# Keys of a block written in runs of 32, and the causal mask added on VectorE instead of TensorE

**Profiler page.** The page is one execution under the profiler, slowest core; times in us unless marked ns, Lnnn a source line. Parts: engine busy times, 40 slices in busy tenths (PEclk is TensorE's granted clock), DMA queues, the critical chain, the costliest instruction groups (busy, mean ns, idle before and its releaser), DMA issues.

```text
span 1083.1 us, 16532 instructions
## 1 busy us (share of the span) xinstructions
PE 966.8 (89%) x4528; PEld 760.1 (70%) x4528; DVE 801.8 (74%) x1022; ACT 643.2 (59%) x1053; POOL 741.3 (68%) x574
## 2 busy tenths in 40 slices
PE   3898899999999999899999999999999998766773
PEld 2777678777877777777877787777777776544553
DVE  6777576868677776777686858776777768979885
ACT  3257664777467755776477746775677646546332
POOL 5446676876866685867687686768586766556765
PEclk9989999999999999999999999999999999989897
DMA  5036551555146542665156514653366517333201
GB/s 189 1 84 159 140 145 37 139 160 150 44 114 171 138 96 64 169 153 138 40 143 161 142 44 120 169 144 86 74 166 154 129 45 205 107 87 83 58 20 59
DMA packets 152521, 122.52 MB, mean 113 GB/s; under 512 B 33584, under 2 KB 132144, under 8 KB 152496
## 3 DMA queue, kind: packets, MB, share of 16 engines
q1 hardware_dynamic: 152496, 122.23, 43.9%
HBM read 44.43 MB, written 2.23 MB: 43 GB/s over the span
## 4 chain that ended last, share of the span: by engine, by line
POOL 38%; issue 33%; DVE 11%; PE 11%; DMA 3%; SPq 2%; ACT 2%; POOLq 1%; DVEq 0%; ACTq 0%
POOL pT L862 22%; POOL rope_a L857 6%; POOL oT_lo L867 4%; POOL wqkv_lo L846 3%; PE ps_s L575 3%; PE ps_r L632 2%; POOL wo_lo L850 2%; DVE rounded L1054 2%; SPq L470 1%; DVE prob L1014 1%; DVE neg_max L1010 1%; DVE stats L935 1%; PE ps_s L661 1%; PE ps_s L600 1%; DMA pT<-prob 1%
## 5 line engine op out<-in xcount | busy, mean ns | idle before, releaser
L862 POOL TENSOR_TENSOR pT<-pT,pT_hi 128x512 fp32r<-128x512 f32 x288 | 389.0, 1373 | 179.6 <-ACT pT_hi L764 178.6
L754 ACT ACTIVATE prob<-ps_s,neg_max 128x128 f32<-128x128 f32 (+7 forms) x256 | 325.0, 1318 | 102.1 <-DVE neg_max L1010 84.0
L764 ACT CAST pT_hi<-pT 128x512 fp32r<-128x512 f32 x288 | 171.9, 619 | 149.9 <-PE ps_o L619 119.2
L1014 DVE STREAM_TRANSPOSE prob<-prob 128x768 f32<-128x768 f32 (+4 forms) x192 | 184.4, 969 | 67.6 <-ACT prob L754 67.0
L1010 DVE TENSOR_REDUCE neg_max<-ps_s 128x2 f32<-128x256 f32 (+5 forms) x192 | 177.8, 942 | 37.4 <-PE ps_s L604 36.7
L600 PE MATMUL ps_s<-kT_hi,qT_hi 128*128 128x512 f32 (+3 forms) x384 | 145.7, 379 | 24.3 <-ACT prob L754 19.7
L617 PE MATMUL ps_o<-pT_hi,v_hi 128*128 128x512 f32 x288 | 126.1, 438 | 28.9 <-DVE o_sb L1029 19.3
L867 POOL TENSOR_TENSOR oT_lo<-o_sb,oT_hi 128x512 fp32r<-128x512 f32 x64 | 90.3, 1411 | 79.3 <-ACT oT_hi L770 79.3
L602 PE MATMUL ps_s<-kT_hi,qT_lo 128*128 128x512 f32 (+3 forms) x384 | 134.3, 350 | 0.0
L601 PE MATMUL ps_s<-kT_lo,qT_hi 128*128 128x512 f32 (+3 forms) x384 | 134.3, 350 | 0.0
L575 PE MATMUL ps_s<-xT_hi,wqkv_hi 128*128 128x512 f32 x384 | 124.6, 406 | 0.0
(11 more groups left out here) (95 smaller groups left out, 1627.5 us busy)
## 6 DMA issues: line engine op xcount, KB each, us to landing
pT<-prob SPq DMA_DIRECT2D x192, 128.0 KB, 2.7
pT<-prob SPq DMA_DIRECT2D x192, 96.0 KB, 2.4
inv_b<-inverses SPq DMA_DIRECT2D x64, 256.0 KB, 3.6
pT<-prob SPq DMA_DIRECT2D x128, 112.0 KB, 2.5
pT<-prob SPq DMA_DIRECT2D x128, 80.0 KB, 2.2
stage<-in_L_attn_wq_dram SPq DMA_DIRECT2D x32, 256.0 KB, 3.0
stage<-in_L_attn_wo_dram SPq DMA_DIRECT2D x64, 128.0 KB, 2.6
pT<-prob SPq DMA_DIRECT2D x64, 64.0 KB, 2.1
```

Of the source, the lines that this page charges most:

```text
L754: nc.scalar.activation(to[:, i], src, ACT.Exp, bias=neg_max[:, c:c + 1], accum_out=row_sum[:, c:c + 1]).then_inc(exp_done, 1)
L764: nc.scalar.copy(by_quad(pT_hi[:, b % HI_BUFS, :]), pT_block(b).bitcast(F32)).then_inc(pT_hi_done, 1)
L862: nc.gpsimd.tensor_tensor(block, block.bitcast(F32), by_quad(pT_hi[:, b % HI_BUFS, :]).bitcast(F32), ALU.subtract).then_inc(pT_lo_done, 1)
L1014: nc.vector.transpose(prob_unit(u), prob_unit(u)).then_inc(prob_turned, 1)
```

**Starting point.**

| | before |
|---|---|
| median of three runs | 1083.26 us |
| the profiled execution, its span | 1084.87 us, 1083.1 us |
| TensorE busy, 4,528 matmuls | 966.8 us (89%) |
| VectorE busy | 801.8 us (74%) |
| GpSimd busy | 741.3 us (68%) |
| ScalarE busy | 643.2 us (59%) |
| mask matmuls (L604), 256 | 60.3 us in the records |
| exponentials (L754), 256, with their reads of the sums | 325.0 us |
| maxima (L1010), 192 | 177.8 us |
| scaling of the output (L1029), 64 | 68.3 us |
| TensorE idle until an exponential freed a bank (L600 after L754) | 19.7 us, 19 times |
| TensorE idle until the output was scaled (L617 after L1029) | 19.3 us, 16 times |
| DMA of the inverses to DRAM and back, 64 each, median to landing | 2.2 us, 3.6 us |

**Reference program.**

```python
scores = jnp.einsum('bhqd,bhkd->bhqk', xq_t, k_t) / jnp.sqrt(jnp.float32(HEAD_DIM))
mask = jnp.where(q_idx[None, :] > q_idx[:, None], -jnp.inf, 0.0).astype(scores.dtype)
scores = scores + mask[None, None, :, :]
attn = jax.nn.softmax(scores.astype(jnp.float32), axis=-1).astype(xq_t.dtype)
out = jnp.einsum('bhqk,bhkd->bhqd', attn, v_t)
out = out.transpose(0, 2, 1, 3).reshape(bsz, seq_len, N_HEADS * HEAD_DIM)
x = x + _layernorm(out @ wo, axis=-1)
x = x + _layernorm(ffn(_layernorm(x, axis=-1)), axis=-1)   # ffn: x and weight rounded to a grid of 15 levels
```

**Patch.** The exponential of a block of 128 keys is written so that run c holds keys 32c to 32c+31, not keys c, c+4, c+8 and so on. Partition 4k+c then gets key 32c+k, so the copy of V before its transposes puts V's keys into the same order. The inverse row sums are stored in DRAM by head and then by query. The causal mask is added by a VectorE pass over the newest 128 keys in the bank, and the 256 matmuls are gone. The lists of stages of every engine are in another order (shown by TensorE's and VectorE's of the loop).

```diff
     ("TensorE", "body"): """
-        S7 P5 O1 O2 U1 W0 O3 S8 S9 O4 S10 S11 O5 W1 O6 S12 S13 W2 S14 O7 O8 O9 S15 S16 S17 O10 O11 W3 O12
-        O13 O14 S18 S19 P0' O15 O16 S20 S21 O17 S22 O18 O19 O20 S23 P1' O21 W4 O22 O23 O24 P2' O25 O26 O27
-        P3' O28 S0' U0' O29 O30 O31 W5 S1' S2' O32 S3' P4' O33 O34 O35 W6 S4' S5' O0' W7 S6'""",
+        U1 O0 S7 O1 O2 S8 S9 S10 W0 O3 O4 O5 S11 S12 W1 O6 S13 S14 O7 W2 O8 O9 S15 S16 S17 O10 O11 W3 S18
+        O12 O13 O14 S19 P0' O15 O16 O17 S20 S21 O18 O19 O20 S22 P1' S23 O21 O22 W4 O23 O24 O25 P2' O26 O27
+        P3' O28 O29 U0' O30 S0' O31 W5 S1' P4' S2' O32 W6 S3' O33 O34 O35 S4' S5' P5' W7 S6'""",
...
     ("VectorE", "body"): """
-        R1 S6 S7 C3 C4 P5 D6 R2 R3 O1 C5 D7 V1 S8 W0 S9 D8 D9 S10 S11 O2 W1 D10 D11 S12 W2 R4 S13 S14 D12
-        D13 O3 S15 S16 D14 D15 S17 R5 D16 D17 S18 S19 O4 D18 P0' R6 S20 D19 W3 S21 S22 D20 D21 O5 S23 P1'
-        D22 D23 R7 C0' W4 P2' C1' O6 C2' P3' V0' S0' S1' D0' W5 S2' S3' D1' R0' D2' D3' P4' O7 S4' W6 S5'
-        D4' O0' D5' W7""",
+        R1 R2 S6 V1 O0 S7 C5 D6 D7 S8 S9 O1 R3 D8 D9 S10 W0 S11 O2 D10 D11 W1 R4 S12 S13 D12 W2 S14 O3 D13
+        D14 S15 S16 S17 D15 R5 D16 S18 S19 O4 D17 D18 D19 P0' S20 O5 S21 S22 D20 D21 W3 R6 S23 D22 P1' R7
+        D23 C0' P2' O6 C1' W4 C2' P3' V0' S0' S1' W5 C3' D0' D1' P4' S2' S3' D2' O7 S4' D3' C4' S5' R0' W6
+        D4' P5' D5' W7""",
...
@@ -337,6 +337,7 @@
         qkT_hi_done = sem("qkT_hi_done")
         qkT_lo_done = sem("qkT_lo_done")
         scores_done = sem("scores_done")
+        masked = sem("masked")
         max_done = sem("max_done")
         exp_done = sem("exp_done")
         prob_turned = sem("prob_turned")
@@ -472,8 +473,8 @@
             def save_inverse(G, t):
                 held(inv_loaded[t % 2], 16 * upto(HALF_TILES, G, t // 2))
                 sp.wait_ge(inv_done, upto(TILES, G, t + 1))
-                dst = inverses[t % 2].rearrange("(q h) -> q h", h=REP)
-                sp.dma_start(dst, row_inv[:, columns_of(t)]).then_inc(inv_saved[t % 2], 16)
+                dst = inverses[t % 2].rearrange("(h q) -> q h", h=REP)
+                sp.dma_start(dst, row_inv[:, columns_of(t)], allow_slow_non_contiguous=True).then_inc(inv_saved[t % 2], 16)
 
             def load_inverse(G, t):
                 held(inv_saved[t % 2], 16 * upto(HALF_TILES, G, t // 2 + 1))
@@ -587,8 +588,6 @@
             def score(banks, g, u, nxt):
                 t, h0, heads = UNITS[u]
                 s = wait_bank(banks, g, "S", u)
-                if first_step(g) and u == 0:
-                    pe.wait_ge(const_made, 3)
                 if h0 == 0:
                     pe.wait_ge(qkT_lo_done, upto(PAIRS, g + nxt, 3 * (t // 4) + 3))
                 q_rows = slice(t * P, (t + 1) * P)
@@ -599,10 +598,7 @@
                         to = ps_s[:, s, at + c0:at + c1]
                         nc.tensor.matmul(to, qT_hi[:, h, q_rows], kT_hi[:, c0:c1], start=True, stop=False)
                         nc.tensor.matmul(to, qT_hi[:, h, q_rows], kT_lo[:, c0:c1], start=False, stop=False)
-                        nc.tensor.matmul(to, qT_lo[:, h, q_rows], kT_hi[:, c0:c1], start=False, stop=c1 < width)
-
-                    last = nc.tensor.matmul(ps_s[:, s, at + t * P:at + width], eye_b[:, 0, :], causal_b[:, :],
-                                            start=False, stop=True)
+                        last = nc.tensor.matmul(to, qT_lo[:, h, q_rows], kT_hi[:, c0:c1], start=False, stop=True)
                 last.then_inc(scores_done, 1)
 
             def values(g, b, nxt):
@@ -721,7 +717,9 @@
                 n = 3 * half + 2
                 act.wait_ge(proj_done, upto(PAIRS, g + nxt, n + 1))
                 act.wait_ge(qkT_lo_done, upto(PAIRS, g + nxt, n - 1))
-                nc.scalar.copy(rope_a[:, n % 2, HALF:2 * HALF], ps_s[:, banks["P", n][0], BANK:2 * BANK]).then_inc(vT_copied, 1)
+                to = rope_a[:, n % 2, HALF:2 * HALF].rearrange("d (i k c) -> d i k c", i=KT, c=QUADS)
+                src = ps_s[:, banks["P", n][0], BANK:2 * BANK].rearrange("d (i c k) -> d i k c", i=KT, c=QUADS)
+                nc.scalar.copy(to, src).then_inc(vT_copied, 1)
 
             def copy_v(banks, g, half, nxt):
                 G = g + nxt
@@ -746,11 +744,11 @@
                     act.wait_ge(inv_done, upto(TILES, G, t - 3))
                 act.wait_ge(turned_placed[u % PROB_BUFS], SAVED * upto(TURNS, G, u // PROB_BUFS))
                 act.wait_ge(max_done, NU * G + u + 1)
-                to = prob_unit(u).rearrange("p (c h j k) -> p h j k c", c=QUADS, h=heads, k=QUAD)
+                to = prob_unit(u).rearrange("p (c h j k) -> p h j c k", c=QUADS, h=heads, k=QUAD)
                 for i in range(heads):
                     c = (REP * t + h0 + i) % 16
                     at = i * apart(u) + scores_at(t)
-                    src = ps_s[:, s, at:at + (t + 1) * P].rearrange("p (j k c) -> p j k c", c=QUADS, k=QUAD)
+                    src = ps_s[:, s, at:at + (t + 1) * P].rearrange("p (j c k) -> p j c k", c=QUADS, k=QUAD)
                     nc.scalar.activation(to[:, i], src, ACT.Exp, bias=neg_max[:, c:c + 1],
                                          accum_out=row_sum[:, c:c + 1]).then_inc(exp_done, 1)
 
@@ -1005,8 +1003,13 @@
                 c = (REP * t + h0) % 16
                 if heads > 1:
                     src = bank[:, 0:heads * apart(u)].rearrange("p (h k) -> p h k", h=heads)[:, :, 0:(t + 1) * P]
+                    newest = src[:, :, t * P:(t + 1) * P]
+                    mask = causal_b[:, :].rearrange("p (a k) -> p a k", a=1).to_broadcast([P, heads, P])
                 else:
                     src = bank[:, scores_at(t):scores_at(t) + (t + 1) * P]
+                    newest, mask = src[:, t * P:(t + 1) * P], causal_b[:, :]
+                nc.vector.tensor_tensor(newest, newest, mask, ALU.add).then_inc(masked, 1)
+                dve.wait_ge(masked, NU * (g + nxt) + u + 1)
                 nc.vector.tensor_reduce(neg_max[:, c:c + heads], src, AX.X, ALU.max, negate=True).then_inc(max_done, 1)
 
             def turn(g, u, nxt):
@@ -1024,10 +1027,10 @@
                 dve.wait_ge(inv_loaded[t % 2], 16 * upto(HALF_TILES, G, t // 2 + 1))
                 dve.wait_ge(oT_lo_done, upto(TILES, G, t))
                 dve.wait_ge(pv_done, upto(NB, G, FIRST_BLOCK[t + 1]))
-                src = ps_o[:, t % OUT_BANKS, :].rearrange("p (a h q) -> p h a q", a=QUADS, h=REP)
-                inv = inv_b[:, t % INV_BUFS, :].rearrange("p (a q h) -> p h a q", a=QUADS, h=REP)
-                nc.vector.tensor_tensor(o_sb[:, :].rearrange("p (h a q) -> p h a q", a=QUADS, h=REP), src, inv,
-                                        ALU.mult).then_inc(o_scaled, 1)
+                to = o_sb[:, :].rearrange("p (h a q) -> p a h q", a=QUADS, h=REP)
+                src = ps_o[:, t % OUT_BANKS, :].rearrange("p (a h q) -> p a h q", a=QUADS, h=REP)
+                inv = inv_b[:, t % INV_BUFS, :].rearrange("p (h a q) -> p a h q", a=QUADS, h=REP)
+                nc.vector.tensor_tensor(to, src, inv, ALU.mult).then_inc(o_scaled, 1)
 
             def add_y(banks, g, t, nxt):
                 if first_step(g) or not isinstance(g, int):
```

More of the change, by code:

```diff
@@ L79 @@
     ("TensorE", "first"): """
-        N0' N1' N2' N3' N4' N5' P0' N6' P1' N7' P2' P3' S0' U0' S1' S2' S3' P4' S4' S5' O0' S6'""",
+        N0' N1' N2' N3' N4' N5' P0' N6' P1' N7' P2' P3' S0' U0' S1' P4' S2' S3' S4' S5' P5' S6'""",
     ("TensorE", "body"): """
-        S7 P5 O1 O2 U1 W0 O3 S8 S9 O4 S10 S11 O5 W1 O6 S12 S13 W2 S14 O7 O8 O9 S15 S16 S17 O10 O11 W3 O12
-        O13 O14 S18 S19 P0' O15 O16 S20 S21 O17 S22 O18 O19 O20 S23 P1' O21 W4 O22 O23 O24 P2' O25 O26 O27
-        P3' O28 S0' U0' O29 O30 O31 W5 S1' S2' O32 S3' P4' O33 O34 O35 W6 S4' S5' O0' W7 S6'""",
+        U1 O0 S7 O1 O2 S8 S9 S10 W0 O3 O4 O5 S11 S12 W1 O6 S13 S14 O7 W2 O8 O9 S15 S16 S17 O10 O11 W3 S18
@@ L85 @@
+        O12 O13 O14 S19 P0' O15 O16 O17 S20 S21 O18 O19 O20 S22 P1' S23 O21 O22 W4 O23 O24 O25 P2' O26 O27
+        P3' O28 O29 U0' O30 S0' O31 W5 S1' P4' S2' O32 W6 S3' O33 O34 O35 S4' S5' P5' W7 S6'""",
     ("TensorE", "last"): """
-        P5 O1 S7 U1 O2 O3 S8 S9 S10 S11 W0 S12 O4 O5 W1 S13 S14 O6 O7 W2 S15 O8 O9 S16 X0 O10 O11 O12 O13
-        O14 S17 S18 S19 W3 X1 S20 S21 S22 O15 O16 O17 O18 S23 W4 O19 O20 X2 O21 O22 O23 O24 O25 X3 O26 O27
-        W5 G0 W6 O28 O29 G1 H0 H1 G2 O30 O31 O32 O33 O34 O35 G3 H2 W7 G4 H3 H4 G5 G6 H5 H6 G7 H7""",
+        U1 S7 O0 S8 O1 O2 S9 S10 S11 W0 S12 O3 O4 S13 O5 W1 O6 O7 O8 O9 S14 S15 S16 W2 O10 O11 S17 S18 W3
@@ L89 @@
+        S19 O12 O13 O14 S20 S21 O15 S22 X0 W4 S23 O16 O17 X1 O18 O19 O20 O21 O22 O23 O24 X2 O25 O26 O27 W5
+        O28 O29 O30 X3 G0 O31 O32 O33 G1 H0 W6 O34 O35 G2 W7 G3 H1 H2 G4 H3 H4 G5 G6 H5 H6 G7 H7""",
     ("ScalarE", "first"): """
-        K0' K1' N0' N1' K2' N2' K3' N3' N4' L0' N5' N6' C0' N7' U0' C1' C2' V0' S0' S1' S2' S3' C3' E0' S4'
-        S5' O0'""",
```

(58 more changed lines are left out.)

**Forecast.** TensorE was taken as the limit inside the repeated group. From 1083 us, less 13 (mask matmuls), 10 (exponentials) and 4 (scaling), plus 3 (VectorE) and 1 (later inverse), came 1060 us, range 1038 to 1081.

**Outcome.** Change in run time: +21.5%.

The changed kernel takes 1314.19 us, the median of four runs (1311.21 to 1319.55), against 1082.91 us before (a median of four runs too, with one more than ahead of the prediction): a ratio of 1.2149 with a 95% interval of 1.2096 to 1.2202. It is 231 us slower.

The account below looks back on a forecast made before the run.

Parts of the forecast that it names:

- which I charge with 1 us: Store of the inverse row sums: going out in 4-byte pieces, it may land later, charged as 1 us of loss.
- The rival way to slower: VectorE in order: mask before every maximum and later inverses starve TensorE 2 us more per group, about 1099 us; slower 0.15.
- 13 us for the mask matmuls: TensorE's score matmuls: removing 256 mask matmuls of about 0.05 us each gains about 13 us on the path.
- 10 for the exponentials: ScalarE's exponentials in runs of 32: half of TensorE's 19.7 us wait for a free score bank won, 10 us.
- 4 for the scaling: Output scaling with unit-stride reads: at most 840 ns, not 1,068; of TensorE's 19.3 us wait, 4 us gained.
- 3 for VectorE: Last part of the kernel, where VectorE is busier: the added masks, mostly hidden elsewhere, charged as 3 us of loss.
- what shortens TensorE moves the end: Repeated group: TensorE busy 118.3 of 122.0 us, so only shortening its work or short waits moves the end.

**Why the prediction was wrong.**

The prediction said 1060 us, 23 us faster, and the kernel became 231 us slower.

**The main cause is the store of the inverse row sums.** The change turned its layout in DRAM from query-major to head-major, so that each partition's 16 contiguous bytes became four pieces of 4 bytes, and the pieces of neighbouring queries, which come from different partitions, lie side by side. The store then landed after 8.7 us instead of 2.2, and other transfers came late: the output weights after 8.7 us instead of 2.6, probabilities of 96 KB after 5.6 instead of 2.4. With the store alone put back the kernel took 1095.87 us: 218 of the 231 us. In the old kernel the scattered store alone made it 1243.15 us, from 1082.11. Not all of this is waiting: between the profiled runs with the store scattered and put back lie 220 us, and TensorE idles for 154 of them. For the other 66 us it is busy longer with the same 4,272 matmuls, at a mean granted clock of 0.877 and not 0.969.

**The step that failed** was the sentence that the inverse goes out in 4-byte pieces, may land later, "which I charge with 1 us". It priced the later landing of one small transfer and put what this does to the other transfers at nothing. The runs showed another thing. With the load that follows made independent of the store, so that nothing waits for it to land, the kernel still took 1315.4 us, and VectorE stood 184.9 us before a load of a constant table. So the price is paid by what is issued behind the store, in a kernel whose probabilities, weights and inverses are all issued by one queue: in the changed kernel 288 DMA packets took longer than 1.5 us, up to 7.0, and 254 of them were not the store's small pieces; before the change there was none. The number of pieces is the smaller part: with the inverses of one head of four, 128 pieces instead of 512, the store still landed after 7.5 us (1253.48 us, 61 less). With the same 128 pieces of 4 bytes placed 16 bytes apart it landed after 2.8 us (1087.94 us). Since 16-byte pieces side by side were fast too (2.2 us), what the slow stores have in common is that pieces of different partitions lie 4 bytes apart. Spacings between 4 and 16 bytes were not tried. How the chip treats such neighbours wasn't seen, so why they are slow stays open.

The Trainium skill, "DMA: Bandwidth & Descriptors", section "Rules for kernel authors", says that a non-contiguous last dimension turns into one descriptor per element and should be rearranged. The trace agrees in the count: the queue moved 177,072 packets after and 152,496 before, and 64 stores of 384 more pieces are the 24,576 between them. The Trainium skill, "DMA: Bandwidth & Descriptors", section "Specifications", says that transfers below 512 B are read, modified and written. By that rule alone all these stores would be alike, since 16-byte pieces and spaced 4-byte pieces are below it too, and those landed after 2.2 and 2.8 us; here it is the spacing of the pieces that tells slow from fast.

**The rival way to slower**, VectorE's mask and later inverses holding up TensorE for about 1099 us, named the inverses, but as a delay of VectorE and at a fourteenth of the size.

**The new lists were not priced at all.** With the store put back they leave the kernel at 1095.87 us; with the lists of before as well it takes 1081.20. They cost 14.7 us. With them VectorE waits 92.7 us for the spread inverses, with the old lists 31.6 us. But TensorE waits less for the scaled output with them (17.0 us, 25.3 with the old lists) and more for exponentials to free a score bank (29.1 us and 11.6), so that the inverses are what costs is not shown; which places in the lists do it was not tried.

**The durations were right, the gains were not.** The long exponential fell from 2,136 to 1,115 ns (about 1 us less was expected), the scaling to 689 ns, the masks took 285 and 426 ns, and without the mask matmul the starts of score matmuls moved from 0.16 to 0.11 us apart. That was to give 13 us for the mask matmuls, 10 for the exponentials and 4 for the scaling, less 3 for VectorE. With the store back and the old lists, mask and exponentials together moved the kernel by a ratio of 0.9988 (0.9975 to 1.0001). With the new lists, putting the mask matmuls back changed nothing that could be measured (1097.16 against 1095.87 us). No run had the runs of 32 or the mask alone with the old lists, so what each gains there is not known.

In the profiled run with the old lists TensorE is busy 21 us less than before (945.6 against 966.8), but idle 16.5 us more (132.8 against 116.3): it waits 15.3 us instead of 19.7 for exponentials (those before projections included), but 25.3 instead of 19.3 for the scaled output, 9.7 instead of 4.0 for VectorE to empty the output bank and 14.6 instead of 9.5 for the quantised weight. All three of these are VectorE, whose busy time rose from 801.8 to 868.2 us.

In that run the scaling was at 1,059 ns again, since the layout that made it faster came with the scattered store. With the inverses of one head stored 16 bytes apart and the new lists it ran at 689 ns beside a fast store, and the kernel took 1087.94 us, 8 less than with the whole store put back; it is one run and its store is smaller too, so what the scaling gave of this is open. So TensorE's busy share of 97% in the loop was read as "what shortens TensorE moves the end"; the waits say that VectorE, in order and with more to do, took most of it back.

**What to carry to other kernels.**

A transfer of a few KB is not cheap because it is small: look at how its pieces lie in DRAM, and if pieces from different partitions would lie 4 bytes apart, as here, keep the layout in which each partition writes one run, and pay for it on the reader's side (here about 0.4 us of VectorE per scaling). When all transfers are issued by one queue, price a slow one by what is issued behind it, and test that by making its reader independent of it. A matmul taken off a busy TensorE gains only what the engine that inherits the work does not give back, and lists ordered anew have to be timed apart from the change that they come with.

**What the runs showed of the hardware.**

Not expected was that the spacing of 4-byte pieces in DRAM decides when a store lands: 128 pieces of 4 bytes landed after 7.5 us when 4 bytes apart and after 2.8 us when 16 bytes apart, and 512 pieces 4 bytes apart after 8.7 us, so four times the pieces added only 1.2 us to the landing (and 61 us to the kernel). Nor that a load of a table with no tie to the store was held up as much as one that waits for it (184.9 and 175.2 us of VectorE's idle time), or that single packets of other transfers took up to 7.0 us beside such a store, and none over 1.5 us before.
